# Later layers' weights prepared while the edge records are sent, and experts in seventeen groups of 125 rows

## The chip, the cores and the metric

The kernel runs on one core of a Trainium2 chip. The metric is the device time of one launch in microseconds, the median of several runs. All times below are microseconds (us) unless marked ns, and times inside a run are counted from the start of its span.

## The reference

Four graph layers and four feed-forward layers are applied in turn to x, 1250 nodes of 1024 numbers, each as x = x + layer(layernorm(x)). The graph has 20,000 edges. What matters here is which weights each layer needs, and in which form:

```python
x = x + attention(ln(x))     # L0_gnn: W_down 1024x256, Wl, Wr; softmax over the edges of a node
x = x + int8_ffn(ln(x))      # L0_ffn: W_in 1024x512 by columns, W_out 512x1024 by rows, rounded to 8 bits
x = x + relational(ln(x))    # L1_gnn: 8 relations, and a gate
x = x + ternary(ln(x))       # L1_ffn
x = x + attention_2(ln(x))   # L2_gnn
x = x + gated(ln(x))         # L2_ffn: w_gate, w_up 352x1024, w_down 1024x352, each row rounded to 8 bits
h = sigmoid(ln(x) @ wenc.T + benc)                               # L3_gnn: wenc 500x1024
x = x + (segment_sum((h @ conv)[src] * weight, dst) + h @ lin.T) @ wdec.T + bdec   # wdec 1024x500
top1 = argmax(ln(x) @ wr + br)                                   # L3_ffn: 8 experts
x = x + gate * (gelu(ln(x) @ w1[top1] + b1[top1]) @ w2[top1] + b2[top1])  # w1 1024x512, w2 512x1024
```

A weight that is written with .T above, or as rows that are rounded, has to be turned (transposed) or scaled once before the matrix products can use it.

## The kernel before

**Frame.** A node's row lies on one of 125 partitions (R), in one of 10 tiles (T). The program is a row of blocks; in a block each engine runs its own list of instructions, and a block ends when all its engines have come to its end. TensorE (PE) multiplies, VectorE (DVE) and ScalarE (ACT) work on tiles, GpSimd (POOL) issues indirect transfers, SyncE (SP) issues all the others. Most products are exact to about f32 by splitting each operand into a high and a low half and adding three products (`products_of_halves`).

**Sorting and sending.** `sort_edges` works out for each of the 20,000 edges its place in a table that is ordered by destination. Edges lie as 160 columns (EP) on 125 partitions. SP loads x (L96), then stores a blank table (L262) and waits for it. POOL then sends the records into the table, a column per indirect transfer (160 "sends", L278 in `Sending.run`); the last of them is followed by a load of the whole sorted table into `by_dst` (L283). The sends are spread over blocks by `SEND_CUTS`: 70 beside `normalize` (l0_norm), 40 beside the product with W_down (l0_down, `columns_product`, L678), 50 beside the product with Wl and Wr (l0_lr, `rows_product`, L611). The next block, the halves block (L1079), computes the linear part of the scores on VectorE (from L1086) and stores the tables that edges gather from; POOL loads `by_dst` a second time in it. Then the scoring block (L1151, first VectorE instruction L1306) gathers by `by_dst`.

**Weights of later layers.** In quantized_ffn VectorE finds the row maxima of W_out (L1811), their inverses, and scales and rounds it (L1818), between the last maximum of the hidden layer and its scale (L1612). `gated_ffn` begins with loads of three matrices (L960), VectorE rounds them (`quantize_rows`, from L981), TensorE turns them (`turn_matrices`, L723), a column of scales goes out to memory and comes back spread over partitions, and only then its `normalize` starts (L375). `convolution_layer` loads wenc, wdec, lin, conv and two biases beside its `normalize` (L410), turns three of them (L723) and starts the encoder product (L678).

**Experts.** The router assigns each row to an expert and orders the rows into groups of one expert each. `experts` runs 12 groups of 250 rows, each as two halves of 125. Per group SP loads w1 (2 MB), b1, w2 (2 MB), b2, and stores two results of 125 rows; POOL copies an index and gathers 125 rows twice; TensorE turns them (L3112), multiplies up and down (L295); ScalarE makes the high halves (L3156 for weights), VectorE the low ones (L3195) and adds the bias (L3212). Afterwards results are gathered back (L2997, L3000) and added to x.

Of the kernel before, what the change touches and what calls it, by code (L numbers as in the profile page):

```python
# [18 lines left out]
I32 = mybir.dt.int32  # L19
# [24 lines left out]
SEND_CUTS = (0, 70, 110, 160, 160)  # L44
# [41 lines left out]
def make_constants(nc, K, edge_inputs):  # L86

    with ExitStack() as st:
        sem = lambda n: semaphore(nc, st, n)
        ones_set, consts_set = sem("ones_set"), sem("consts_set")  # L90
        with nc.Block() as block:
            @block.sync
            def _(sp):
                for dst, src in edge_inputs:
                    sp.dma_start(dst, src).then_inc(K.edges_in, 16)
                sp.dma_start(K.X[:, :, :], K.x_dram.rearrange("(t p) d -> p t d", p=R)).then_inc(K.x_in, 16)  # L96

            @block.vector
            def _(dve):
                dve.memset(K.ones[:, :], 1.0).then_inc(ones_set, 1)  # L100
                dve.wait_ge(consts_set, 3)
                dve.tensor_copy(K.identb[:, :], K.ident[:, :])
                for h in range(4):
                    dve.tensor_copy(K.ident4b[:, h, :], K.ident[:, :])
# [14 lines left out]
def sort_edges(nc, K, key, pay, tile_node, table, name, beside=None):  # L119
# [5 lines left out]
    with ExitStack() as st:  # L125
# [19 lines left out]
        with nc.Block() as block:  # L145
            if beside is not None:
                @block.gpsimd
                def _(pool):
                    beside(pool)

            @block.vector
            def _(dve):
# [57 lines left out]
                for b in range(T):  # L210
# [4 lines left out]
                    if b:  # L215
# [11 lines left out]
                                         in1=tmp[:, :].unsqueeze(2), op0=ALU.mult, op1=ALU.add)  # L227
# [32 lines left out]
            def _(sp):  # L260
# [3 lines left out]
                sp.wait_ge(table_blank, 16)  # L264
# [735 lines left out]

def attention_layer(nc, K, I):
# [11 lines left out]
    with ExitStack() as st:  # L1013
# [4 lines left out]
        att, att_fifth, att_rest = sb("att", [128, HID]), sb("att_fifth", [128, HID]), sb("att_rest", [128, HID])  # L1018
# [7 lines left out]
        with ExitStack() as s2:  # L1026
# [7 lines left out]
            normalize(nc, K, XT, "l0_norm", rms=I["L0_gnn_rms_w"], beside=part(0), prefetch=[  # L1034
# [4 lines left out]
                (att[:, :], I["L0_gnn_att"].rearrange("h d -> (h d)").unsqueeze(0).broadcast_to([128, HID]), weights_in)])  # L1039
            columns_product(nc, "l0_down", [XT[:, :, :]], [w_down[:, :, :]], 128, 2,  # L1040
                            lambda act, m, c0, c1, p: act.activation(hT[:, m, c0:c1], p, ACT.Copy),
                            loaded=[(weights_in, 80)], beside=part(1))
# [4 lines left out]
            rows_product(nc, "l0_lr", [hT[:, :, :]], [w_lr[:, :, :]], 2 * HID, keep, beside=part(2))  # L1047


# [20 lines left out]
        with ExitStack() as s2:  # L1070
# [3 lines left out]
            with ExitStack() as s3:  # L1074
# [514 lines left out]
def quantized_ffn(nc, K, I):  # L1589
# [7 lines left out]
    with ExitStack() as st:  # L1597
# [4 lines left out]
        row_max, row_inv = sb("row_max", [128, FC]), sb("row_inv", [128, FC])  # L1602
# [14 lines left out]
        with ExitStack() as s2:  # L1617
# [6 lines left out]
            with ExitStack() as s3:  # L1624
# [3 lines left out]
                with nc.Block() as block:  # L1628
                    @block.sync
                    def _(sp):  # L1630
# [3 lines left out]
                        sp.dma_start(w_out[:, :, :], I["L0_ffn_W_out"].rearrange("(c p) n -> p c n", p=128)).then_inc(out_in, 16)  # L1634
# [54 lines left out]
            with ExitStack() as s3:  # L1689
# [13 lines left out]
                with nc.Block() as block:  # L1703
                    @block.vector
                    def _(dve):
# [105 lines left out]
                        dve.tensor_reduce(row_max[:, :], w_out[:, :, :], AX.X, ALU.max, apply_absolute_value=True)  # L1811
                        dve.drain()
                        dve.tensor_scalar(row_max[:, :], row_max[:, :], 1e-8, None, ALU.max)
                        dve.drain()
                        divide(dve, 127.0, row_max[:, :], row_inv[:, :], [temps[:, n, 0:FC] for n in range(6)])
                        dve.tensor_scalar(row_max[:, :], row_max[:, :], 1.0 / 127, None, ALU.mult)
                        for c in range(FC):
                            dve.tensor_scalar(w_out[:, c, :], w_out[:, c, :], row_inv[:, c:c + 1], ROUND, ALU.mult, ALU.add)  # L1818
                        dve.drain()
# [861 lines left out]
def gated_ffn(nc, K, I):  # L2681
# [3 lines left out]
    with ExitStack() as st:  # L2685
# [4 lines left out]
        m_g, m_u, m_d = sb("m_g", [FP, FC]), sb("m_u", [FP, FC]), sb("m_d", [128, KC])  # L2690
        clips = sb("clips", [128, 2])
# [4 lines left out]
        m_table = K.scratch("f2_m", [D, 1])  # L2696
        with ExitStack() as s2:
            sb2 = lambda n, s, d=F32: s2.enter_context(nc.sbuf_tensor(f"f2_{n}", s, d))
            w_g, w_u, w_d = sb2("w_g", [FP, FC, D]), sb2("w_u", [FP, FC, D]), sb2("w_d", [128, KC, F])
            q_g, q_u, q_d = (sb2("q_g", [FP, FC, D], BF16), sb2("q_u", [FP, FC, D], BF16), sb2("q_d", [128, KC, F], BF16))  # L2700
            inv = sb2("inv", [128, KC])
            transfers(nc, [(w_g[:, :, :], I["L2_ffn_w_gate"].rearrange("(c p) n -> p c n", p=FP)),
                           (w_u[:, :, :], I["L2_ffn_w_up"].rearrange("(c p) n -> p c n", p=FP)),
                           (w_d[:, :, :], I["L2_ffn_w_down"].rearrange("(c p) n -> p c n", p=128)),
                           (clips[:, 0:1], I["L2_ffn_clip_x"].unsqueeze(0).broadcast_to([128, 1])),
                           (clips[:, 1:2], I["L2_ffn_clip_down"].unsqueeze(0).broadcast_to([128, 1]))], "f2_w")

            def body(dve):
                for w, q, m, p in ((w_g, q_g, m_g, FP), (w_u, q_u, m_u, FP), (w_d, q_d, m_d, 128)):
                    n = w.shape[1]  # L2710
                    quantize_rows(dve, w[:, :, :], m[:, :], w[:, :, :], inv[0:p, 0:n])
                    dve.tensor_copy(q[:, :, :], w[:, :, :])
                    dve.tensor_scalar(m[:, :], m[:, :], 1.0 / 127, None, ALU.mult)
                    dve.drain()
            on_vector(nc, body)
# [585 lines left out]
```

## Time and profile before

| what | value |
|---|---|
| median of 3 runs | 4822.25 us (4816.63 to 4828.69) |
| the profiled execution's own time | 4818.03 us |
| its span, first to last instruction | 4816.2 us |
| mean granted TensorE clock | 0.845 of full speed |
| busy: TensorE, VectorE, ScalarE, POOL | 71%, 59%, 28%, 28% |

Busy shares are averages over the eight layers, which have different limits; what a change in one stage can be worth is read from that stage's own rows. The span ends 1.8 us short of the time. The profiled execution lies 4.2 us under the median.

### The profile page before, as it was taken

Reading aid. Unit: us, or ns where it says so; the run is one execution under the profiler, and the core shown is the slowest. Engines: PE = TensorE matmul, PEld = TensorE weight load, DVE = VectorE, ACT = ScalarE, POOL = GpSimd, SP = SyncE. Lnnn points to the kernel's source line nnn. Section 1 sums busy time; section 2 is a strip of 40 time slices with the busy share of each in tenths; the row PEclk is TensorE's granted clock in tenths of the full one; section 3 lists DMA queues with packets and bytes.
Section 4 is the critical chain, followed back from the end, with each engine's and each line's share of the span. In section 5 each row is a group of like instructions: output and inputs, shape, how many; then the busy total and the mean of one; then the engine's idle time right before and its main releaser. Section 6 shows DMA issues by size and latency. Waiting matters only on the chain. (4 is left out here: it accounts for less than half of the span.)

```text
span 4816.2 us, 53013 instructions
## 1 busy us (share of the span) xinstructions
PE 3416.2 (71%) x15494; PEld 2440.3 (51%) x15494; DVE 2850.0 (59%) x4872; ACT 1359.5 (28%) x2236; POOL 1328.0 (28%) x1371
## 2 busy tenths in 40 slices
PE   1417767722499999999998986689234978745883
PEld 1206656411377777777766743349222522345772
DVE  4039976666866675777789846537555157413552
ACT  1002200234222223766667821112021100113330
POOL 4746557100064531322244400000000057011101
PEclk8659967655799999999999998899665999957986
DMA  2027734200044544555545521101101057117663
GB/s 76 3 69 197 180 84 125 73 0 0 24 142 156 163 137 119 168 153 151 156 142 159 164 96 73 44 11 42 38 3 55 11 150 195 23 43 209 222 219 111
DMA packets 224033, 504.13 MB, mean 105 GB/s; under 512 B 58565, under 2 KB 72453, under 8 KB 222430
## 3 DMA queue, kind: packets, MB, share of 16 engines
q0 software_dynamic: 105936, 250.80, 19.4%
q1 hardware_dynamic: 117870, 250.46, 15.5%
q8 instruction: 123, 2.02, 0.2%
q14 instruction: 104, 0.85, 0.1%
HBM read 407.79 MB, written 93.12 MB: 104 GB/s over the span
## 5 line engine op out<-in xcount | busy, mean ns | idle before, releaser
L2123 PE MATMUL l_ps<-l_w_high,l_left_high 128*125 128x512 f32 x1600 | 658.6, 412 | 42.9 <-DVE l_left_low L2091 42.9
L2123 PE MATMUL l_ps<-l_w_low,l_left_high 128*125 128x512 f32 x1600 | 656.8, 411 | 0.0
L2123 PE MATMUL l_ps<-l_w_high,l_left_low 128*125 128x512 f32 x1600 | 655.4, 410 | 0.0
L2279 POOL DMA_INDIRECT l1s_g<-Y,by_dst x336 | 320.7, 954 | 585.6 <-DVE l1s_g_low L2335 517.6
L2123 PEld LDWEIGHTS l_ps<-l_w_high,l_left_high 128*125 128x125 f32 x1600 | 299.5, 187 | 127.9 <-issue 53.5
L2123 PEld LDWEIGHTS l_ps<-l_w_high,l_left_low 128*125 128x125 f32 x1600 | 299.4, 187 | 76.3 <-issue 0.8
L2123 PEld LDWEIGHTS l_ps<-l_w_low,l_left_high 128*125 128x125 f32 x1600 | 299.4, 187 | 73.7 <-issue 0.6
L2091 DVE TENSOR_TENSOR l_left_low<-l_XT,l_left_high 128x1000 fp32r<-128x1000 f32 x200 | 239.5, 1198 | 129.7 <-ACT l_left_high L2087 115.5
L2239 DVE TENSOR_SCALAR pairs_starts<-pairs_nodes,by_dst 128x250 bf16<-128x250 f16 x840 | 225.3, 302 | 138.3 <-PE pairs_ps L2215 133.0
L2083 ACT ACTIVATE l_out<-l_ps 125x512 f32<-125x512 f32 x180 | 107.2, 596 | 608.3 <-PE l_ps L2123 526.4
L2349 DVE TENSOR_TENSOR X<-X,l1s_ps 125x512 f32 x336 | 229.6, 683 | 75.6 <-PE l1s_ps L2318 47.6
L2335 DVE SCALAR_TENSOR_TENSOR l1s_g_low<-l1s_g,l_inv_edge,l1s_g_high 128x512 fp32r<-128x512 f32 x336 | 251.2, 748 | 30.5 <-ACT l1s_hot L2302 30.2
L2300 ACT ACTIVATE l1s_g_high<-l1s_g,l_inv_edge 128x512 fp32r<-128x512 f32 x336 | 239.5, 713 | 70.3 <-DMA l1s_g<-Y,by_dst 69.7
L762 POOL DMA_INDIRECT l_g<-H,by_dst x168 | 159.2, 948 | 317.4 <-issue 287.1
L2215 PE MATMUL pairs_ps<-pairs_starts,pairs_ends 128*125 128x250 bf16 x840 | 228.1, 272 | 12.1 <-DMA pairs_ends<-hot_table 11.3
L278 POOL DMA_INDIRECT dst_table<-pay_dst x160 | 191.9, 1200 | 108.1 <-issue 105.5
L2818 PE MATMUL l_sum_ps<-l_g,l_onehot 128*125 128x500 f32 x336 | 182.3, 626 | 50.4 <-issue 17.0
L484 POOL PARTITION_ALL_REDUCE f_x_max<-f_norm_most x1 | 1.3, 1343 | 773.8 <-DVE f_norm_most L451 773.8
L2087 ACT ACTIVATE l_left_high<-l_XT 128x1000 fp32r<-128x1000 f32 x200 | 207.6, 1039 | 8.9 <-PE l_ps L2123 8.6
L1157 POOL DMA_INDIRECT l_g<-xl_halves,by_dst x168 | 164.8, 981 | 136.8 <-issue 77.3
L1384 PE MATMUL l0b_acc_ps<-l0b_right,l0b_hot 128*125 128x256 f32 x336 | 169.3, 599 | 46.1 <-DVE l0b_right L1463 45.6
L1066 POOL DMA_INDIRECT l0b_g<-xl,by_dst x168 | 176.3, 1050 | 80.8 <-issue 47.8
(676 smaller groups left out, 7647.5 us busy)
## 6 DMA issues: line engine op xcount, KB each, us to landing
f_w<-in_L_ffn_w_dram SPq DMA_DIRECT2D x24, 2048.0 KB, 8.2
Y<-l_out SPq DMA_DIRECT2D x160, 250.0 KB
l_w<-in_L_gnn_weight_dram SPq DMA_DIRECT2D x128, 256.0 KB, 5.7
pairs_ends<-hot_table POOLq DMA_DIRECT2D x105, 250.0 KB, 4.8
f_results<-f_y SPq DMA_DIRECT2D x24, 500.0 KB
X<-in_x_dram SPq DMA_DIRECT2D x2, 5000.0 KB
l_gate_rows_in<-l_kept SPq DMA_DIRECT2D x10, 1000.0 KB
pair_count<-pairs_counts POOLq DMA_DIRECT2D x5, 1220.7 KB
```

Source lines behind the costliest of these rows:

```text
L278: pool.indirect_dma_start(self.table[:, :], bass.IndirectOffsetOnAxis(ap=self.pay[:, e, REC:REC + 1], axis=0), self.pay[:, e, 0:REC], None ...
L1066: pool.indirect_dma_start(g2[:, j % RING, :], None, xl, bass.IndirectOffsetOnAxis(ap=K.by_dst[:, j, SRC:SRC + 1], axis=0)).then_inc(gather ...
L2087: act.activation(left_high[:, n % 2, :, :], columns(n), ACT.Copy).then_inc(high_full, 1)
L2091: dve.tensor_tensor(left_low[:, n % 2, :, :], columns(n), left_high[:, n % 2, :, :].bitcast(F32), ALU.subtract).then_inc(left_full, 1)
L2123: last = pe.matmul(ps[u][:, :], a, b, start=m == 0, stop=m == len(todo) - 1)
L2215: pe.matmul(pair_ps[:, ds(b, 1), 0:WIDE].rearrange("p a c -> p (a c)"), ends[:, e % RING, u, :], starts[:, u, :], start=False, stop=False, ...
L2239: dve.tensor_scalar(starts[:, u, :], nodes[:, p * WIDE:(p + 1) * WIDE], rec[:, j, SRCF:SRCF + 1], None, ALU.is_equal).then_inc(built[u], 1)
L2279: pool.indirect_dma_start(g[:, s % GR, :], None, Y[v], bass.IndirectOffsetOnAxis(ap=K.by_dst[:, j, YROW:YROW + 1], axis=0)).then_inc(gathe ...
L2300: act.activation(g_high[:, s % HR, :], g[:, s % GR, :], ACT.Identity, scale=inv_edge[:, j, :])
L2335: dve.scalar_tensor_tensor(out=g_low[:, s % HR, :], in0=g[:, s % GR, :], scalar=inv_edge[:, s % NT, :], in1=g_high[:, s % HR, :].bitcast(F ...
L2349: dve.tensor_tensor(a, a, ps_sum[s % BANKS][:, :], ALU.add).then_inc(absorbed, 1)
L2818: return pe.matmul(ps[:, 0:M], onehot[:, u, :], g[:, u, :], start=True, stop=True)
```

## The change

It has two parts.

First, work on weights moves from later layers into the first stage, and the sends are spread differently. The load of x is issued behind the blank table; POOL starts sends inside the sorting block as soon as the blank table has landed and the places are written; a new block of the class `EarlyWeights` stands between l0_lr and the halves block. Its raw matrices are loaded beside l0_down (eight transfers) and l0_lr (W_out). In it VectorE rounds w_gate, w_up, W_out and w_down, TensorE turns wenc, lin and wdec (20 parts in f32) and w_gate, w_up and w_down (24 parts in bf16), ScalarE copies each part into a ring, and SP stores it into scratch tables in memory. 46 sends stand beside it. The later layers load these tables in place of the raw matrices.

Second, `experts` runs 17 groups of 125 rows, written out without a loop. Weights come in halves of 1 MB. The up product has the rows as the stationary operand and gives [125 x 512], which is copied to memory on the core and turned back by four transposes. The index copy on POOL is gone.

```diff
-SEND_CUTS = (0, 70, 110, 160, 160)
+SEND_CUTS = (0, 6, 44, 73, 89, 135, 160)
...
-                sp.dma_start(K.X[:, :, :], K.x_dram.rearrange("(t p) d -> p t d", p=R)).then_inc(K.x_in, 16)
...
                 @block.gpsimd
                 def _(pool):
+                    pool.wait_ge(table_blank, 16)
+                    pool.wait_ge(pos_ready, 1)
                     beside(pool)
...
-                sp.wait_ge(table_blank, 16)
+                sp.dma_start(K.X[:, :, :], K.x_dram.rearrange("(t p) d -> p t d", p=R)).then_inc(K.x_in, 16)
...
+class EarlyWeights:
...
+    def prepare(self, beside):
...
+                @block.gpsimd
+                def _(pool):
+                    beside(pool)
...
+                                for q in range(n):
+                                    last = pe.transpose(ps[j % 4][0:cp, q * rp:(q + 1) * rp], src[:, b + q, c * cp:(c + 1) * cp],
+                                                        ident[0:rp, 0:rp])
+                                last.then_inc(self.turned, 1)
...
+                    whole_rows(self.w_g, whole_g, K.f2_m_g[:, :], FP, self.g_in, self.g_ready)
+                    dve.drain()
+                    whole_rows(self.w_u, whole_u, K.f2_m_u[:, :], FP, self.u_in, self.u_ready)
+                    dve.drain()
+                    row_max = K.f0_row_max
+                    dve.wait_ge(self.out_in, 16)
...
+                    dve.wait_ge(self.turned, turned_g)
+                    whole_rows(self.w_d, whole_d, self.m_d[:, :], 128, self.d_in, self.d_ready).then_inc(self.scales_ready, 1)
...
-            rows_product(nc, "l0_lr", [hT[:, :, :]], [w_lr[:, :, :]], 2 * HID, keep, beside=part(2))
-
+            rows_product(nc, "l0_lr", [hT[:, :, :]], [w_lr[:, :, :]], 2 * HID, keep, beside=part(3), prefetch=early.last_loads())
+            early.prepare(part(4))
...
-                        send.run(pool, SEND_CUTS[3], SEND_CUTS[4])
+                        send.run(pool, SEND_CUTS[5], SEND_CUTS[6])
...
-                        for c in range(FC):
-                            dve.tensor_scalar(w_out[:, c, :], w_out[:, c, :], row_inv[:, c:c + 1], ROUND, ALU.mult, ALU.add)
...
-            on_vector(nc, body)
-            on_scalar(nc, lambda act: act.activation(clips[:, :], clips[:, :], ACT.Sigmoid))
-            turn_matrices(nc, K, "f2_turn", [(q_g[:, :, :], w_gT[:, :, :], 128), (q_u[:, :, :], w_uT[:, :, :], 128),
-                                             (q_d[:, :, :], w_dT[:, :, :], FP)])
...
+            normalize(nc, K, XT, "f2_norm", magnitude=x_max, prefetch=[
+                (flat(w_gT[:, :, :]), K.f2_w_gT, weights_in), (flat(w_uT[:, :, :]), K.f2_w_uT, weights_in),
...
+                    normalize(nc, K, XT, "l3_norm", prefetch=[
+                        (flat(w_encT[:, :, :]), K.l3_w_encT, enc_in),
+                        (b_enc[:, :], I["L3_gnn_benc"].rearrange("(c p) -> p c", p=MP), enc_in),
...
-    ROWS = 2 * R
-    GROUPS = -(-((N + NE * (ROWS - 1)) // ROWS) // 2) * 2
-    S = 2 * GROUPS
+    ROWS = R
+    GROUPS = (N + NE * (ROWS - 1)) // ROWS
+    S = GROUPS
...
+                for g in range(S):
+                    if g + 1 < S:
+                        after = of(g + 2) if g + 2 < S else None
+                        if after is not None:
+                            load_w1(g + 2, after)
+                        if g:
+                            store(g - 1)
+                        load_w2(g + 1, e)
...
+                for g in range(S):
+                    up(g)
+                    if g + 1 < S:
+                        turn_x(g + 1)
+                    turn_h(g)
+                    if g:
+                        down(g - 1)
+                down(S - 1)
```

On POOL, the first stage from the end of the constants to the scoring block, before (L278 are the sends, L58 clears the semaphores of a block that has ended, a BRANCH is the start or end of a block):

```order
L278 DMA dst_table<-pay_dst 21504x8 x70
L403 UNCONDITIONAL_BRANCH
L58 ISA x13
L665 UNCONDITIONAL_BRANCH
L278 DMA dst_table<-pay_dst 21504x8 x40
L663 UNCONDITIONAL_BRANCH
L58 ISA x2
L585 UNCONDITIONAL_BRANCH
L278 DMA dst_table<-pay_dst 21504x8 x50
L283 DMA by_dst<-dst_table 128x1344
```

and of the change, the last two of its six parts, behind 6, 38, 29 and 16 sends in four blocks ahead of them:

```order
L583 UNCONDITIONAL_BRANCH
L58 ISA x10
L1066 UNCONDITIONAL_BRANCH
L278 DMA dst_table<-pay_dst 21504x8 x46
L1065 UNCONDITIONAL_BRANCH
L58 ISA x28
L1234 UNCONDITIONAL_BRANCH
L278 DMA dst_table<-pay_dst 21504x8 x25
L283 DMA by_dst<-dst_table 128x1344
```

The three blocks that held sends have become six, and the second load of `by_dst` is gone.

On SP, one group of the experts' loop before (f_w is w1, then w2; f_b is b1, then b2):

```order
L3088 DMA f_w<-in_L_ffn_w_dram 128x8x512
L3089 ISA
L3089 DMA f_b<-in_L_ffn_b_dram 128x4x1
L3091 DMA f_w<-in_L_ffn_w_dram 128x4x1024
L3092 ISA
L3092 DMA f_b<-in_L_ffn_b_dram 125x1024
L3100 DMA f_results<-f_y 125x1024 x2
```

and of the change, one of its groups:

```order
L3188 DMA f_w<-in_L_ffn_w_dram 128x4x512
L3188 ISA
L3188 DMA f_w<-in_L_ffn_w_dram 128x4x512
L3203 DMA f_results<-f_y 125x1024
L3196 DMA f_w<-in_L_ffn_w_dram 128x2x1024 x2
L3198 ISA
L3198 DMA f_b<-in_L_ffn_b_dram 128x4x1
L3199 ISA
L3199 DMA f_b<-in_L_ffn_b_dram 125x1024
```

The bytes of weights in a group are the same, for half as many rows and one result; the store of a group's predecessor stands between the loads of w1 and w2.

## Rows read from the trace of the kernel before

**Rows 1.** The page's busy times and its row of the costliest groups for the sends
```profile
PE 3416.2 (71%) x15494; PEld 2440.3 (51%) x15494; DVE 2850.0 (59%) x4872; ACT 1359.5 (28%) x2236; POOL 1328.0 (28%) x1371
...
L278 POOL DMA_INDIRECT dst_table<-pay_dst x160 | 191.9, 1200 | 108.1 <-issue 105.5
```
**Rows 2.** Timeline of SP, 0 to 48 us: start us, duration us, what [idle before <-releaser]
```profile
2.32 0.34 SPq L96 DMA_DIRECT2D X<-in_x_dram  x1
5.35 26.54 SPq L262 DMA_DIRECT2D dst_table<-sort_dst_blank  x1
```
**Rows 3.** Timeline of POOL, 40 to 305 us
```profile
48.85 1.41 POOL L278 DMA_INDIRECT dst_table<-pay_dst  x1 [46.92 <-issue]
50.56 1.19 POOL L278 DMA_INDIRECT dst_table<-pay_dst  x1 [0.30 <-issue]
...
161.65 1.19 POOL L278 DMA_INDIRECT dst_table<-pay_dst  x1 [4.53 <-issue]
...
225.60 1.19 POOL L278 DMA_INDIRECT dst_table<-pay_dst  x1 [2.53 <-SPq L583]
...
300.74 1.19 POOL L278 DMA_INDIRECT dst_table<-pay_dst  x1 [0.30 <-issue]
```
**Rows 4.** Groups of instructions on POOL, 69.9 to 89.8 us: xcount | busy us, mean ns
```profile
L278 POOL DMA_INDIRECT dst_table<-pay_dst x13 | 17.3, 1331 | 4.0 <-issue 4.0
```
**Rows 5.** Timeline of VectorE, 28 to 350 us
```profile
30.50 0.44 DVE L226 SCALAR_TENSOR_TENSOR pay_dst<-sort_dst_pos,sort_dst_tmp 125x160 int32<-125x160 f32 x1
...
309.53 0.29 DVE L1086 TENSOR_SCALAR l_att_fifth<-l_att 128x256 f32<-128x256 f32 x1 [63.42 <-PEq L583]
...
346.80 0.06 DVE L1306 MEMSET l_minus_far<- 128x1 f32 x1 [9.41 <-PEq L1079]
```
**Rows 6.** Groups of instructions on TensorE, 47 to 300 us
```profile
L678 PE MATMUL l_down_ps<-l_XT,l_w_down 128*128 128x417 f32 (+1 forms) x96 | 36.6, 545 | 68.1 <-PEq L403 68.1
```
**Rows 7.** Timeline of VectorE, 1210 to 1240 us
```profile
1218.18 4.41 DVE L1811 TENSOR_REDUCE f_row_max<-f_w_out 128x4 f32<-128x4096 f32 x1
...
1231.02 0.15 DVE L1612 TENSOR_SCALAR f_h_max<-f_h_max 128x1 f32<-128x1 f32 x1
```
**Rows 8.** Timeline of VectorE, 3400 to 3500 us
```profile
3431.96 4.42 DVE L981 TENSOR_REDUCE f_m_g<-f_w_g 88x4 f32<-88x4096 f32 x1 [25.88 <-PEq L956]
...
3467.66 0.17 DVE L2713 TENSOR_SCALAR f_m_d<-f_m_d 128x8 f32<-128x8 f32 x1
...
3494.90 5.44 DVE L375 BATCH_NORM_STATS2 stats<-X 125x6 f32<-125x512 f32 x9 [16.61 <-PEq L956]
```
**Rows 9.** Timelines of SP and TensorE, 3670 to 3760 us
```profile
3715.40 7.09 SPq L410 DMA_DIRECT2D l_b_dec<-in_L_gnn_bdec_dram  x1
...
3729.71 5.02 PE L723 MATMUL l_turn_ps<-ident,l_hT 125*128 125x125 f32 x32 [18.30 <-DMA l_b_dec<-in_L_gnn_bdec_dram]
...
3743.57 16.68 PE L678 MATMUL l_enc_ps<-l_XT,l_w_encT 128*125 128x417 f32 x47 [1.92 <-PEq L713]
```
**Rows 10.** Stretches: us, busy of PE, PEld, DVE, ACT, POOL; PEclk, DMA share, GB/s
```profile
8.00:38.00 30.00, 1.41 (x5) 1.31 (x6) 24.07 (x76) 0.00 (x0) 0.00 (x0) 1.00 0.36 147
4343.20:4377.90 34.70, 3.83 (x16) 3.10 (x17) 7.02 (x6) 7.28 (x7) 8.44 (x12) 0.50 0.99 240
4377.90:4739.70 361.80, 317.75 (x1904) 282.78 (x1904) 173.65 (x126) 138.46 (x151) 33.56 (x36) 0.91 0.59 200
4505.00:4517.00 12.00, 8.42 (x65) 8.19 (x64) 3.25 (x4) 3.71 (x8) 2.34 (x2) 0.89 0.98 348
4526.00:4534.00 8.00, 8.00 (x54) 7.21 (x53) 3.21 (x2) 3.72 (x2) 0.00 (x0) 1.00 0.30 105
```
**Rows 11.** Groups of instructions on ScalarE and VectorE, 4343 to 4749 us
```profile
L3156 ACT ACTIVATE f_w_high<-f_w 128x2048 fp32r<-128x2048 f32 x48 | 89.2, 1910 | 142.5 <-PE f_down L295 72.6 <-DMA f_b<-in_L_ffn_b_dram 69.9
...
L3195 DVE TENSOR_TENSOR f_w_low<-f_w,f_w_high 128x2048 fp32r<-128x2048 f32 x48 | 107.9, 2289 | 60.0 <-ACT f_w_high L3156 60.0
```
**Rows 12.** Timeline of POOL, 4740 to 4750 us
```profile
4748.75 0.18 POOL L2997 COPY f_back_index<-f_place 125x1 int32<-125x1 int32 x1 [109.69 <-issue]
```

More of the change, by code:

```diff
@@ new lines, in up @@
+                def up(g):
+                    pe.wait_ge(x_full, g + 1)
+                    if g:
+                        pe.wait_ge(h_taken, g)
+                    for k in range(KC):
+                        if k % 4 == 0:
+                            pe.wait_ge(w1_split, 2 * g + k // 4 + 1)
+                        last = products_of_halves(pe, upper[:, :], [(x_high[:, k, :], x_low[:, k, :])],
+                                                  [(w1_high[:, k, :], w1_low[:, k, :])], start=k == 0, stop=k == KC - 1)
+                        if k % 4 == 3:
+                            last.then_inc(up_done, 1)
@@ new lines, in _ @@
+                top_w1(0, 0)
+                top_x(0)
+                top_w1(0, 1)
+                top_w2(0)
+                for g in range(S):
+                    act.wait_ge(up_done, 2 * g + 2)
+                    act.activation(h_rows[:, :], upper[:, :], ACT.Copy).then_inc(h_taken, 1)
+                    if g + 1 < S:
+                        top_w1(g + 1, 0)
+                        top_x(g + 1)
+                        top_w1(g + 1, 1)
+                    hidden(g)
+                    if g:
+                        top_w2(g)
@@ L3216, in _, with low_w, low_w1, low_w2 @@
-                groups(dve, first, body)
+                def low_w(g, q, w, high, low, top, split):
+                    part = halves_of(w, q)
+                    dve.wait_ge(top, 2 * g + q + 1)
+                    dve.tensor_tensor(low[:, part, :], w[:, part, :], high[:, part, :].bitcast(F32), ALU.subtract).then_inc(split, 1)
+                def low_w1(g, q):
+                    low_w(g, q, w1, w1_high, w1_low, w1_top, w1_split)
+                def low_w2(g):
+                    for q in range(2):
+                        low_w(g, q, w2, w2_high, w2_low, w2_top, w2_split)
@@ new lines, in low_x, with take @@
+                def low_x(g):
+                    dve.wait_ge(x_top, g + 1)
+                    for q in range(2):
+                        last = dve.tensor_tensor(x_low[:, 4 * q:4 * q + 4, :], turn[:, q, 0:4 * R].rearrange("p (c r) -> p c r", c=4),
+                                                 x_high[:, 4 * q:4 * q + 4, :].bitcast(F32), ALU.subtract)
+                    last.then_inc(x_full, 1)
+                def take(g):
+                    dve.wait_ge(down_done, 2 * g + 2)
+                    if g >= 2:
+                        dve.wait_ge(stored[g % 2], 16 * (g // 2))
+                    dve.tensor_tensor(y[:, g % 2, :], lower[:, :], b2[:, g % 2, :], ALU.add).then_inc(consumed, 1)
@@ new lines, in _ @@
+                low_w1(0, 0)
+                low_x(0)
+                low_w1(0, 1)
+                low_w2(0)
+                for g in range(S):
+                    if g + 1 < S:
+                        low_w1(g + 1, 0)
+                        low_x(g + 1)
+                        low_w1(g + 1, 1)
+                    dve.wait_ge(h_top, g + 1)
+                    dve.tensor_tensor(h_low[:, g % 2, :, :], hT[:, :, :], h_high[:, g % 2, :, :].bitcast(F32), ALU.subtract).then_inc(h_full, 1)
+                    if g:
+                        take(g - 1)
+                        low_w2(g)
@@ L3219 @@
+                take(S - 1)
 class Shared:
```

467 lines of the change are left out of this document (264 added, 203 removed).

## The prediction, made before the changed kernel was run

> **What bounds the kernel now.** I read the page first. No engine is busy all the time: TensorE leads with 3416.2 of 4816.2 us [rows 1], so the limit changes from stage to stage, and I went through the stages that the diff touches, each by the timeline of the engines that wait in it.
>
> *First stage.* The sends set its length. The profile books 160 of them at 1200 ns [rows 1], and one follows another after 1.19 + 0.30 = 1.49 us [rows 3]. They run from 48.85 to 300.74 + 1.19 = 301.93: 253.1 us, of which 160 x 1.49 = 238.4 is their own beat and 14.7 is lost. Two block changes cost 4.53 and 2.53 us of idle time where 0.30 is usual [rows 3], 6.5 together; 8.2 is left for short stalls and for disturbance by VectorE. Then the halves block runs alone, 309.53 to 346.80 [rows 5], 37.3 us in which no send is left to cover it. The sends begin late because SP's blank table is issued right behind the 5 MB of x (2.32 and 5.35, the second issue lasting 26.54 [rows 2]); VectorE had the places written at 30.50 + 0.44 = 30.94 [rows 5].
>
> *Later weights.* In quantized_ffn VectorE works on W_out from 1218.18 to 1231.02 with nobody beside it [rows 7]. In gated_ffn its norm starts at 3494.90; the layer's first VectorE instruction is at 3431.96 behind 25.88 idle, so the layer began at 3406.1 [rows 8]. In convolution_layer SP's last issue ends at 3715.40 + 7.09 = 3722.5, TensorE, idle for 18.30, starts the turns at 3729.71, and the encoder product starts at 3743.57 [rows 9].
>
> *Experts.* From the first load to the first up product 34.7 us, then 361.8 us for 12 groups, 30.15 each, with TensorE busy 317.75 of them [rows 10], then 9.0 until POOL can begin to gather back [rows 12]: 405.5 us. Two windows tell what happens within a group: while weights arrive the DMA share is 0.98 at 348 GB/s, while results of 125 rows go out it is 0.30 at 105 GB/s [rows 10]. 0.30 is about 5 of 16 engines. The x load, 125 rows too, shows 0.36 at 147 GB/s [rows 10]. So these five engines carry a sixteenth of the weights each, and all of b2, the results and part of the gathers; I count per 250 rows 12.5 for weights and b1 (4.19 MB at 348 GB/s is 12.1), 4.1 for b2 (0.51 MB at about 125 GB/s, an estimate between the two windows), 8.2 for two results and some 3.6 for two gathers: 28.4 of the 30.15. They are the bound as much as TensorE with 317.75 / 12 = 26.5.
>
> The Trainium skill states this rule in "DMA: Bandwidth & Descriptors", section "Why a DMA increments its semaphore by 16 and not by 1": a transfer is shared by the largest number up to 16 that divides its slowest dimension on both sides, which for 125 is 5. The shares of 0.30 and 0.36 agree. It speaks against smaller groups, since these do nothing about the five.
>
> **The change, part by part.**
>
> *Sends.* They can start at about 31.2 in place of 48.85. The beat stays: 238.4. Block changes are five: with 13 semaphores cleared one cost 4.53, with 2 it cost 2.53, so 2.17 + 0.18 each; for 7, 13, 2, 10 and 28 that is 3.4, 4.5, 2.5, 4.0 and 7.2, less 0.30 each 20.1. The 8.2 stays. New is VectorE's work beside 46 sends. In the norm 13 sends took 17.3 us, 1.8 more than 13 x 1.19, beside 8.9 us of VectorE rows [rows 4]; the 8.9 is the tile-wise scaling there. Prepare's VectorE work is about 48.7 us (12.8 for W_out [rows 7], 35.9 for the three matrices, 3431.96 to 3467.83 [rows 8]); priced alike it would be 9.8, but reductions and short operations are in it, so I take 5.5, ends 0 and 9.8. Last send: 31.2 + 238.4 + 20.1 + 8.2 + 5.5 = 303.4.
>
> "SBUF — State Buffer", in the part on the DVE-blocks-DMA trap, is a page of the Trainium skill that says more: while VectorE holds the shared port for a two-port operation, GpSimd cannot write descriptors at all. By it prepare would cost up to 48.7; the norm's 1.8 beside 8.9 is far from this, so the sum goes by the row.
>
> Cover: l0_down has 36.6 us of TensorE [rows 6] beside 29 sends of 43.2. Prepare's own chain is the 48.7 of VectorE, then turns, copies, stores and the scales' way, for which gated_ffn needed 27.1 (3467.83 to 3494.90): 75.8 at most against 46 x 1.49 + 5.5 = 74.0 of sends. The halves block's 37.3 stands beside 25 x 1.49 = 37.3 and the load of the table. From the last send's end to the next block it took 309.53 - 301.93 = 7.6, so scoring starts at 311.0 in place of 346.80: **-36**. Ends: -26 when prepare or l0_lr outlasts its sends by ten, -44 without stalls.
>
> *W_out*: 12.8 gone, less the wait for the all-reduce that was under it: **-12** (10 to 12.8). *gated_ffn*: 3494.90 - 3406.1 = 88.8, the loads that replace it lying beside its norm: **-88** (80 to 88.8). *convolution_layer*: without turns and waits the encoder could start at 3729.71 - 18.30 = 3711.4, 32 us earlier; but SP still issues transfers of 125 rows in the norm's block, and the block ends with the last issue. I take 3719.5, **-24** (18 to 30). Cover gone would cost the same sums back.
>
> *Experts.* Per group the weights stay at 12.5 and serve 125 rows; b2 4.1, one result 4.1, one gather 1.8: 22.5 on the five engines. Ends 20.9 (the faster rate for 125 rows, shorter gather) and 24.0 (22.5 by the 28.4 to 30.15 of before). TensorE needs 26.5 / 2 = 13.2, VectorE 173.65 / 24 = 7.2 plus half its weight work again (4 x 2.289 = 9.2 per group [rows 11]), about 12; neither binds. From first load to first up product some 25 (first half 1 MB, no index copy), 16 x 22.5 = 360, 17 for the last group, 9.0 to the end: 411 against 405.5: **+5** (-30 to +30 with ends of entry and tail).
>
> Sum: -36 - 12 - 88 - 24 + 5 = -155. The profiled execution took 4818.03, 1.8 more than its span and 4.2 less than the median 4822.25; 4818.0 - 155 = 4663, on the median's scale **4667**.
>
> **The rivals.**
>
> (a) *The five engines don't bind.* If small transfers slip between the weights, a group is as long as its weights with a little more, about 16.5: 25 + 16 x 16.5 + 17 + 9 = 315, 96 less than counted, 4571. For it: before, the bytes of a group would allow it at full share; against: the shares of 0.30 in stretches where results go out.
>
> (b) *Prepare outlasts its sends, or its VectorE work stops them.* Every us past the slack of nearly nothing shifts scoring. With 33 late (transposes waiting for ring slots, or sends stopped for most of the 48.7) the gain in the first stage is 3, in all 4700. For it: 44 stores in one block; against: 75.8 already holds the whole chain of gated_ffn one after the other.
>
> (c) *Slower.* Each weight half has one buffer, so load, high half and low half could run one after the other: 3.0 + 2 for landing, 1.91 and 2.289 [rows 11], 9.1 a half, 36.4 a group, 16 x (36.4 - 22.5) = +222, 4889. The point of decision is a group of 22.5 + 155 / 16 = 32.2. Against it: four halves have four buffers, and before overlapped whole matrices.
>
> (d) *TensorE falls to its lower level.* It is busy 13.2 of 22.5; the entry shows a granted clock of 0.50, the groups 0.91 [rows 10]. At 1.2 GHz a group takes 25.4 of TensorE, 16 x 2.9 = +46, 4713.
>
> **How the numbers follow.** My forecast 0.68, (a) 0.10, (b) 0.12, (c) 0.03, (d) 0.07. The range 4622 to 4710 holds the forecast with the ends of its terms (experts -30, first stage -8, convolution -6; experts +30, first stage +10) and (b). A measurement of this kernel tells about 0.3% (14 us) from no change. All but (c) are faster by more: 0.96, within 0.01, slower 0.03.
>
> **What would show it.** First send near 31, last near 302, first scoring instruction near 311; norm of gated_ffn starting right behind the layer before; the encoder product some 24 us nearer to its norm; expert groups 22.5 apart with TensorE waiting for weights whose five engines are full, and a stage about as long as before. A group of 16 to 17 or over 25 us, or a prepare block much over 76 us, would make the forecast wrong.

## The result and the profile after

The changed kernel took 4707.92 us (median of 4 runs, 4705.90 to 4713.77); before took 4825.47 over 4 runs. The ratio is 0.9761, 95% interval 0.9743 to 0.9779: faster by 117.6 us where 155 was forecast. The profiled execution took 4709.79 with a span of 4708.0, 108.2 under the span of before [rows 1]; stages are compared between these two executions.

Where the 108.2 went is read from the same places in both traces:

| place | before | after | gain there, forecast | measured |
|---|---|---|---|---|
| first scoring instruction of VectorE | 346.80 | 341.31 | 36 | 5.5 |
| W_out in quantized_ffn: last maximum to the scale | 12.9 | 0.7 | 12 | 12.2 |
| start of gated_ffn to its norm | 88.8 | 0.3 | 88 | 88.5 |
| encoder product, counted from the start of its norm | 63.0 | 32.6 | 24 | 30.4 |
| experts, first load to gathering back | 405.5 | 439.2 | -5 | -33.7 |

The five rows sum to 102.9; stages that nobody edited were 5.3 shorter in all between the two executions, with differences of up to 6.7 in either direction on the way. The encoder row is counted from SP's first load in the block of the norm, at 3680.61 before and 3574.66 after. Two rows miss, the first by 30.5 and the last by 28.7.

The three middle rows first: VectorE around W_out, VectorE in gated_ffn, TensorE in convolution_layer (timelines of after; they answer to [rows 7 to 9]).

```profile
1205.95 0.16 DVE L1963 TENSOR_REDUCE f_most<-f_h_tops 128x1 f32<-128x3 f32 x1
1206.67 0.15 DVE L1766 TENSOR_SCALAR f_h_max<-f_h_max 128x1 f32<-128x1 f32 x1 [0.56 <-POOL f_h_max L1973]
...
3388.64 11.96 DVE L375 BATCH_NORM_STATS2 stats<-X 125x6 f32<-125x512 f32 x20 [0.31 <-PEq L2691]
...
3607.28 53.06 PE L678 MATMUL l_enc_ps<-l_XT,l_w_encT 128*125 128x417 f32 x151 [1.58 <-PEq L403]
```

Nothing but 0.56 us for the all-reduce stands between the two rows of W_out. The norm of gated_ffn starts right behind the layer before it, and the encoder product right behind its norm's block. This work is gone from where it stood.

Now the first stage. Timeline of POOL after, a row for each block's first send, some of those that took long, one that did not beside VectorE's reduction, and the last (it answers to [rows 3]):

```profile
31.87 1.53 POOL L278 DMA_INDIRECT dst_table<-pay_dst  x1 [29.91 <-issue]
...
46.98 1.18 POOL L278 DMA_INDIRECT dst_table<-pay_dst  x1 [6.01 <-issue]
...
109.53 1.19 POOL L278 DMA_INDIRECT dst_table<-pay_dst  x1 [5.08 <-issue]
...
165.03 1.19 POOL L278 DMA_INDIRECT dst_table<-pay_dst  x1 [12.55 <-SPq L583]
...
192.34 1.19 POOL L278 DMA_INDIRECT dst_table<-pay_dst  x1 [3.75 <-issue]
...
202.99 2.84 POOL L278 DMA_INDIRECT dst_table<-pay_dst  x1 [0.30 <-issue]
...
269.58 1.18 POOL L278 DMA_INDIRECT dst_table<-pay_dst  x1 [13.70 <-issue]
...
284.44 1.75 POOL L278 DMA_INDIRECT dst_table<-pay_dst  x1 [4.72 <-issue]
...
289.48 2.88 POOL L278 DMA_INDIRECT dst_table<-pay_dst  x1 [0.30 <-issue]
...
301.03 1.18 POOL L278 DMA_INDIRECT dst_table<-pay_dst  x1 [0.30 <-issue]
...
305.77 4.33 POOL L278 DMA_INDIRECT dst_table<-pay_dst  x1 [0.31 <-issue]
...
331.29 1.19 POOL L278 DMA_INDIRECT dst_table<-pay_dst  x1 [0.30 <-issue]
```

The first send is at 31.87, as forecast (31.2), and the beat is 1.49 still. But the last one ends at 332.48 in place of 303.4. Three places hold most of the difference: 12.55 idle ahead of 165.03 (behind l0_down), 13.70 idle ahead of 269.58 in the middle of prepare's sends, and the last 25 sends, which take 48.0 us (284.44 to 332.48) in place of 37.3, one of them 4.33 for itself. SP and VectorE beside them:

```profile
111.60 24.76 SPq L698 DMA_DIRECT2D early_dec<-in_L_gnn_wdec_dram  x1
...
156.38 7.34 SPq L698 DMA_DIRECT2D f_clips<-in_L_ffn_clip_down_dram  x1
164.11 0.38 SPq L632 DMA_DIRECT2D l_XT<-in_L_ffn_W_out_dram  x1
...
252.13 0.43 SPq L1148 DMA_DIRECT2D f_m<-early_m_d  x1
...
202.30 2.47 DVE L1109 CAST l_XT<-X 88x4096 bf16<-88x4096 f32 x1
...
288.48 2.82 DVE L1255 TENSOR_TENSOR l_left_halves<-l_LR,l_left_halves 125x2560 fp32r<-125x2560 f32 x1
...
299.75 2.82 DVE L1262 TENSOR_REDUCE l_e_self<-l_work 125x40 f32<-125x2560 f32 x1
...
302.89 6.86 DVE L1268 COPY l_sel<-ident4b 32x4000 bf16<-32x4000 bf16 x3
341.31 0.06 DVE L1460 MEMSET l_minus_far<- 128x1 f32 x1 [31.56 <-PEq L1233]
```

SP's issues beside l0_down queue up: one lasts 24.76 us, the last ends at 163.72, eleven us behind the block's last send (152.5). In the halves block four VectorE operations of 2.82 us with two inputs (288.48 to 299.67) stand beside sends of 2.43 to 2.88, each of which ends 1.05 to 1.06 us behind the operation beside it, and the copies, 6.86 in all, beside sends of 2.95 and 4.33; the send that lies within the reduction of 2.82 took 1.18. The scoring instruction waited 31.56 us for the block to end: VectorE is done at 309.75, and the rest of the sends keep their beat.

Experts: the stage's edges on SP and POOL, then ScalarE's group for the hidden layer, then three stretches (columns as in [rows 10]):

```profile
4202.78 1.02 SPq L3188 DMA_DIRECT2D f_w<-in_L_ffn_w_dram  x2
...
4641.99 0.19 POOL L3111 COPY f_back_index<-f_place 125x1 int32<-125x1 int32 x1 [135.07 <-issue]
...
L3314 ACT ACTIVATE f_hT<-f_h_turn,f_b 128x125 f32<-128x125 f32 x68 | 19.3, 367 | 209.5 <-issue 194.3 <-DMA f_b<-in_L_ffn_b_dram 15.2
...
4240.00:4630.00 390.00, 241.99 (x968) 193.30 (x969) 190.30 (x129) 167.19 (x196) 14.43 (x12) 0.78 0.76 226
4423.00:4427.00 4.00, 4.00 (x18) 3.17 (x18) 3.19 (x3) 0.00 (x0) 0.00 (x0) 0.97 0.98 339
4435.00:4439.00 4.00, 0.00 (x0) 0.00 (x0) 1.89 (x3) 3.67 (x7) 0.00 (x0) 0.73 0.58 190
```

A group takes 23.8 us (w1 loads at 4256.57 and 4566.30 are 13 groups apart). ScalarE waits 209.5 us in all ahead of its hidden layer. TensorE is idle more than a third of the time, the DMA share is 0.76, and swings within a group between 0.98 and 0.58.

### The profile page after: what moved, and what is told of

Read it like the earlier page. It is cut to its first block and busy times, and to the rows that moved or that the text cites. A ratio compares the mean times of both kernels' runs of the same rounds, so it can differ in the third digit from the quotient of the medians.

```text
span 4708.0 us, 51272 instructions
## 1 busy us (share of the span) xinstructions
PE 3358.4 (71%) x14594; PEld 2364.9 (50%) x14594; DVE 2857.3 (61%) x4831; ACT 1414.2 (30%) x2329; POOL 1322.1 (28%) x1339
## 5 line engine op out<-in xcount | busy, mean ns | idle before, releaser
L278 POOL DMA_INDIRECT dst_table<-pay_dst x160 | 208.2, 1301 | 122.3 <-issue 109.8
L2932 PE MATMUL l_sum_ps<-l_g,l_onehot 128*125 128x500 f32 x336 | 182.6, 627 | 45.8 <-issue 25.4
## 6 DMA issues: line engine op xcount, KB each, us to landing
f_w<-in_L_ffn_w_dram SPq DMA_DIRECT2D x68, 1024.0 KB, 10.7
```

Source lines behind the costliest of these rows:

```text
L278: pool.indirect_dma_start(self.table[:, :], bass.IndirectOffsetOnAxis(ap=self.pay[:, e, REC:REC + 1], axis=0), self.pay[:, e, 0:REC], None ...
L2932: return pe.matmul(ps[:, 0:M], onehot[:, u, :], g[:, u, :], start=True, stop=True)
```

## Experiments

All ratios below are against the kernel before, run on the same chip in turns; absolute medians of before differ by up to 0.3% from chip to chip, so ratios are compared, not microseconds. Two of the eleven kernels were run once only, for their traces.

**The experts: a ring of waits, or full engines?** In the changed kernel the biases of the next group are issued last, behind w2, and ScalarE's hidden layer waits for them: 9 us from one hidden layer to that issue, then 14 to 17 until they land. So I first held that a group is this ring. Its rival was the five engines of the prediction.

```diff
-        b1, b2 = sb("b1", [128, 2, FC]), sb("b2", [R, 2, D])
+        b1, b2 = sb("b1", [128, 3, FC]), sb("b2", [R, 3, D])
...
                             store(g - 1)
+                        if after is not None:
+                            load_b(g + 2, after)
                         load_w2(g + 1, e)
```

> The changed kernel with the experts' biases in a ring of three, issued one group earlier (behind the result store, ahead of w2). Theory of the loop: a group of the changed kernel (23.8 us) is a ring of waits, namely hidden layer, add, result store, w2, biases at the end of the queue, next hidden layer, in which the biases take 14 to 17 us to land. With the biases early the next ring is the one through w2 (some 19 to 20 us a group): experts about 60 us shorter, total about 4645. Rival, the five engines are full: the same bytes go through them, a group stays at 22.5 or more, total no lower than about 4687.

Measured: 4688.59 us, ratio 0.9740 (0.9721 to 0.9758); against 0.9761 for the changed kernel that is no difference that the intervals separate. The stage took 431.9 us, a group still 23.8 (w1 loads at 4304.05 and 4542.39, ten apart). ScalarE's groups of weights (w2) and hidden layer, 4250 to 4540 us, and that stretch:

```profile
L3303 ACT ACTIVATE f_w_high<-f_w 128x2048 fp32r<-128x2048 f32 x24 | 45.8, 1910 | 131.7 <-DMA f_w<-in_L_ffn_w_dram 131.7
...
L3320 ACT ACTIVATE f_hT<-f_h_turn,f_b 128x125 f32<-128x125 f32 x48 | 13.4, 368 | 0.0
...
4250.00:4540.00 290.00, 178.93 (x730) 141.95 (x729) 144.44 (x97) 130.69 (x147) 14.44 (x12) 0.80 0.80 240
```

The wait is gone from the hidden layer (0.0) and stands ahead of w2's halves, 131.7 us for their transfer. The share is 0.80, as in the same stretch of the changed kernel. As the limit of the changed kernel the ring falls: a wait that is taken away comes back at the next transfer. The packets recorded in the two traces speak for its rival: within this stretch of 290 us fewer than five were in flight for 3.1 us in the changed kernel and for 3.5 here, and five or six for 42.6 and 58.2. That fits five engines that hardly ever stop beside others that do, though a packet does not name its engine.

The second run leaves the waits as they are and moves b2 and the results, 125 rows each, as 112 and 13 rows:

```diff
-                    sp.dma_start(b2[:, g % 2, :], I["L3_ffn_b2"][ds(e, 1)].broadcast_to([R, D])).then_inc(bias_in[g % 2], 16)
+                    for p0, p1 in ((0, 112), (112, R)):
+                        sp.dma_start(b2[p0:p1, g % 2, :], I["L3_ffn_b2"][ds(e, 1)].broadcast_to([p1 - p0, D])).then_inc(bias_in[g % 2], 16)
...
-                    sp.dma_start(results[g * R:(g + 1) * R, :], y[:, g % 2, :]).then_inc(stored[g % 2], 16)
+                    for p0, p1 in ((0, 112), (112, R)):
+                        sp.dma_start(results[g * R + p0:g * R + p1, :], y[p0:p1, g % 2, :]).then_inc(stored[g % 2], 16)
```

> The changed kernel with b2 and the results of the experts moved as 112 and 13 rows in place of 125. Theory of the five engines: these transfers leave the five engines, a group falls from 23.8 to 16 to 18 us, the stage gets 90 us shorter or more, total about 4615. Theory of the loop: only the landing of b2 gets shorter, by 3 to 4 us a group, total about 4650. If the 125 rows don't matter: 4708.

Measured: 4635.06 us, ratio 0.9631 (0.9614 to 0.9648), stage 368.1 us, a group 19.6. That is 4.2 less per group, short of what the five engines promised (16 to 18) and near to what the loop did (3 to 4 less), so this run alone would not decide; the run before it does. Both together:

> Both edits in the experts: biases a group ahead, and 112 and 13 rows. With the five engines relieved, the ring through the biases should be the next limit (a group of 19.6 us in the run with the split alone, where weights need 12.5): a group of 16 to 18, total about 4600. If something else limits now (the ring through w2, or the engines), no change against 4635.

Measured: 4617.04 us, ratio 0.9562 (0.9546 to 0.9578), stage 346.4 us, a group 18.9. The same stretch of the two runs:

```profile
4250.00:4540.00 290.00, 212.16 (x889) 169.80 (x888) 174.33 (x117) 151.24 (x176) 14.70 (x11) 0.85 0.90 282
...
4250.00:4540.00 290.00, 226.06 (x949) 178.61 (x948) 186.93 (x124) 166.97 (x188) 18.36 (x12) 0.88 0.99 296
```

The share rises from 0.80 to 0.90 and 0.99, and the time with five or six packets in flight falls to 10.6 and 0.5 us of the 290. So the five engines were the bound, and the ring through the biases was the next one: with the engines relieved, the edit that had been worth nothing is worth 0.7%. Now all sixteen are full, at 296 GB/s; a group stops at 18.9, above the 16 to 18 that were expected.

**Are smaller groups worth anything?** The experts of before in the changed kernel, without and with the same split:

```diff
-    ROWS = R
-    GROUPS = (N + NE * (ROWS - 1)) // ROWS
-    S = GROUPS
+    ROWS = 2 * R
+    GROUPS = -(-((N + NE * (ROWS - 1)) // ROWS) // 2) * 2
+    S = 2 * GROUPS
...
```

> The changed kernel with the experts of before (12 groups of 250 rows, and the router's group size). If the expert part costs what the two traces say (439.2 against 405.5 us), the total falls by about 33, to 4675; if the stages before it pay for a part of that difference, by less.

Measured: 4669.61 us, ratio 0.9708 (0.9688 to 0.9729): with the experts of before the rest of the change is worth 2.9%, and the new experts take some 0.5% of it back, 26 us, near to the 33.7 of the traces.

> The changed kernel with the experts of before (12 groups of 250 rows) and the split of b2 and results into 112 and 13 rows. If the five engines bound those groups too, a group falls from 30.15 to about 27 (TensorE needs 26.5), the stage from 402 to about 365, the total from 4670 to about 4632. If they are bound by TensorE alone: no change from 4670.

Measured: 4678.24 us, ratio 0.9690 (0.9674 to 0.9707), stage 402.4 us. Timeline of SP, w1 loads of three groups, and the stretch:

```profile
4363.70 0.42 SPq L3202 DMA_DIRECT2D f_w<-in_L_ffn_w_dram  x1
...
4394.35 0.41 SPq L3202 DMA_DIRECT2D f_w<-in_L_ffn_w_dram  x1
...
4423.46 0.42 SPq L3202 DMA_DIRECT2D f_w<-in_L_ffn_w_dram  x1
...
4250.00:4540.00 290.00, 254.24 (x1503) 225.35 (x1502) 144.69 (x107) 115.66 (x126) 33.52 (x36) 0.90 0.64 215
```

A group stays at about 30; the split does nothing here, with a share of 0.64 and TensorE busy for 254.24 of 290. So the groups of 250 were not bound by the five engines, contrary to what I had read from [rows 10]; the groups of 125 were. With the split and early biases 17 groups take 346.4 where 12 with the split take 402.4; the 12 were not run with early biases.

**The first stage: where do POOL's idle times come from?** The idle time within a block stands at its fortieth send: before the change at sends 40, 110 and 150, which are the fortieth of their blocks, 2.4 us each; after it at 129, the fortieth of prepare's block, 13.70. First, cuts without a fortieth:

```diff
-SEND_CUTS = (0, 6, 44, 73, 89, 135, 160)
+SEND_CUTS = (0, 6, 44, 81, 97, 136, 160)
```

> The changed kernel with the sends cut as 6, 38, 37, 16, 39, 24: no block has a fortieth send, and l0_down has eight more. Theory: the idle 13.7 us come at the fortieth send of a block (before the change 2.4 us came there three times), whatever goes on beside it, and are gone; the 12.55 idle behind l0_down fall to about 3. Then prepare ends by its own last store, and scoring starts about 10 us earlier than at 341.3, total about 4698. Rival, the stall belongs to the stores at the end of prepare that fill the queues: it stays at 250 to 270 us, at another send, total about 4700 to 4708 too, so the place of the stall decides.

Measured: 4699.69 us, ratio 0.9767 (0.9747 to 0.9788), the same as the changed kernel; scoring at 335.82, 5.5 earlier. POOL at the last long send of prepare and the first of the halves block:

```profile
250.47 2.42 POOL L278 DMA_INDIRECT dst_table<-pay_dst  x1 [0.30 <-issue]
...
280.55 1.75 POOL L278 DMA_INDIRECT dst_table<-pay_dst  x1 [15.74 <-issue]
```

No idle time is left inside the block, but 15.74 stand ahead of the next one: the block now ends by the landing of prepare's last store. Behind l0_down, where some 3 us of idle time were expected, 9.41 stayed. Then 41 sends beside the norm and 26 beside l0_down:

```diff
-SEND_CUTS = (0, 6, 44, 73, 89, 135, 160)
+SEND_CUTS = (0, 6, 47, 73, 89, 135, 160)
```

> The changed kernel with 41 sends beside the norm and 26 beside l0_down (38 and 29). Theory of the fortieth send: a stall appears at the fortieth of the norm's block, about 2.4 us since few transfers run there, and the one in prepare stays at its fortieth, 10 us or more. Rival, the stall comes with the stores at the end of prepare or after a number of sends in all (129): none in the norm. Total within 5 us of the changed kernel.

Measured, one run: 4710.13 us. The fortieth of the norm and that of prepare:

```profile
108.85 1.19 POOL L278 DMA_INDIRECT dst_table<-pay_dst  x1 [2.40 <-issue]
...
274.18 1.19 POOL L278 DMA_INDIRECT dst_table<-pay_dst  x1 [14.05 <-issue]
```

A stall has appeared at the fortieth send of the norm, 2.40 us, though it is the 46th in all; so the place counts from the block's start. In prepare it lasts 14.05. What makes it long there? SP has just stored w_down's scales as 1024 single numbers, at 252.13, and the list of transfers between 250 and 272 us of the changed kernel gives them 16.1 us to land:

```profile
f_m<-early_m_d SPq DMA_DIRECT2D x1, 4.0 KB, 16.1
```

So the scales were turned on TensorE and stored as 8 rows:

```diff
+                    pe.wait_ge(self.scales_ready, 1)
+                    pe.transpose(ps_f[0][0:8, 0:128], self.m_d[:, :], K.ident[:, :]).then_inc(self.m_turned, 1)
...
-                        sp.dma_start(K.f2_m_table.rearrange("(c p) a -> p (c a)", p=128), self.m_d[:, :]).then_inc(self.scales_out, 16)
+                    sp.dma_start(K.f2_m_table.rearrange("(c p) a -> c (p a)", p=128), self.m_turn[:, :]).then_inc(self.scales_out, 16)
```

> The changed kernel, where the column of w_down's scales is turned on TensorE and stored as 8 rows of 128 numbers, in place of 1024 single numbers. Theory: the fortieth send of prepare's block waits for the code behind it, and that for the store of single numbers (issued 252.1, landing 16.1 us later); so the idle 13.70 us fall to about 2.4, as at the fortieth sends before the change, scoring starts about 11 us earlier (330), total about 4697. Rival, the wait belongs to the sends themselves or to W_out's 2 MB: it stays at 10 us or more, total 4708.

Measured: 4703.41 us, ratio 0.9756 (0.9737 to 0.9776), in the total not separated from the changed kernel. POOL at the fortieth send, VectorE at scoring:

```profile
260.70 1.19 POOL L278 DMA_INDIRECT dst_table<-pay_dst  x1 [4.75 <-issue]
...
332.35 0.06 DVE L1465 MEMSET l_minus_far<- 128x1 f32 x1 [31.50 <-PEq L1238]
```

The stall fell from 13.70 to 4.75 and scoring came 9.0 earlier. So it is the store of single numbers that made most of the short stall long; what the 2.35 above the usual 2.40 are is not shown. What the fortieth send waits for by itself stays open: the profile says only "issue". That it is the code behind it would fit a count from the block's start, but no transfer of instructions stands in those stretches, and convolution_layer issues 168 gathers in one block without such a stall, so this is argued, not shown.

Next the 12.55 behind l0_down. The loads of wenc and lin and prepare's stores were split like the experts' transfers, on top of their split:

```diff
+                *[(self.lin[a:b], by_chunk("L3_gnn_lin_weight", self.MP)[a:b], self.lin_in) for a, b in ((0, 112), (112, self.MP))],
...
-                                sp.dma_start(dst[:, col:col + n * rp], ring[0:cp, i % slots, 0:n * rp]).then_inc(stored[i % slots], 16)
+                                for a, b2 in (((0, 112), (112, cp)) if cp == MP else ((0, cp // 2), (cp // 2, cp))):
+                                    sp.dma_start(dst[a:b2, col:col + n * rp], ring[a:b2, i % slots, 0:n * rp]).then_inc(stored[i % slots], 16)
```

> The run with 112 and 13 rows in the experts (4635), and the same split for the loads of wenc and lin beside l0_down and for the stores of prepare. Theory: SP's issues beside l0_down wait for the five engines, and hold the block 10 us past its last send; with the split the idle 12.55 us fall to 3 to 5, prepare's f32 stores no longer hold the transposes, total about 4622 (scoring at about 328 in place of 341.3). Rival: the block waits for something else (code, or the product), and the idle time stays: 4633.

Measured: 4639.49 us, ratio 0.9605 (0.9589 to 0.9621) against 0.9631 (0.9614 to 0.9648) of the run with the split in the experts alone, which the intervals do not separate. Scoring came at 337.64 where about 328 was expected. POOL's two places, and SP's issues:

```profile
159.39 1.19 POOL L278 DMA_INDIRECT dst_table<-pay_dst  x1 [5.98 <-SPq L583]
...
265.99 1.19 POOL L278 DMA_INDIRECT dst_table<-pay_dst  x1 [15.72 <-issue]
...
115.99 15.66 SPq L698 DMA_DIRECT2D early_w_u<-in_L_ffn_w_up_dram  x1
...
147.28 0.43 SPq L698 DMA_DIRECT2D f_clips<-in_L_ffn_clip_down_dram  x1
```

SP is done at 147.71 in place of 163.72, before the block's last send, and the idle time fell from 12.55 to 5.98: the loads on five engines had held the block, in the changed kernel by SP's queue. SP's queue is not the whole of it. In the run with cuts of 39 the sends beside l0_down and SP's last issue both ended at 164.6, and the next block still started its sends at 174.05; what held it there the profile does not say. The stall in prepare stayed, at 15.72, with the scales still stored as single numbers.

Last the halves block: all of its 25 sends beside prepare instead.

```diff
-SEND_CUTS = (0, 6, 44, 73, 89, 135, 160)
+SEND_CUTS = (0, 6, 44, 73, 89, 160, 160)
```

> The changed kernel with all of the last 71 sends beside prepare and none in the halves block. The 25 sends that move then stand beside little VectorE work and take 1.49 us each (37) in place of the 48.0 they took in the halves block; but the halves block has no cover for its 37 us. Theory: the prepare block's sends end at about 317, scoring starts at about 360, total about 4728. If sends are slow beside the halves for another reason than VectorE (queues, the table), the moved 25 stay at 1.9 us each.

Measured, one run: 4735.28 us. POOL at prepare's fortieth and last send, and VectorE at scoring:

```profile
270.68 1.19 POOL L278 DMA_INDIRECT dst_table<-pay_dst  x1 [14.04 <-issue]
...
316.92 1.19 POOL L278 DMA_INDIRECT dst_table<-pay_dst  x1 [0.30 <-issue]
...
364.97 0.06 DVE L1460 MEMSET l_minus_far<- 128x1 f32 x1 [9.65 <-PEq L1233]
```

From 270.68 to 316.92 + 1.19 are 32 sends in 47.4 us, 1.48 each, where VectorE has nothing left to do; in the halves block 25 took 48.0. So VectorE makes them slow there, and the block without them is bare: scoring at 364.97.

**All that gained, in one.** The experts' two edits, the splits and the scales turned, as above, and other cuts:

```diff
-SEND_CUTS = (0, 6, 44, 73, 89, 135, 160)
+SEND_CUTS = (0, 6, 45, 79, 95, 134, 160)
```

> All edits that gained, in one: biases a group ahead and transfers of 112 and 13 rows in the experts, the same split in the first stage, the scales turned, and sends cut as 6, 39, 34, 16, 39, 26, so that no block has a fortieth. Experts as in the run with both edits there (ratio 0.956), first stage shorter by the sums of its parts: 12.55 to about 5 behind l0_down, 13.70 to nothing: scoring at about 322 in place of 341.3, some 18 us less than the run with both expert edits, about 4600. If the halves block with its 26 sends beside VectorE is what holds: only 8 less.

Measured: 4601.84 us, ratio 0.9546 (0.9525 to 0.9566), the fastest of all, if by less than the intervals separate from 0.9562. Scoring at 324.47:

```profile
166.17 1.19 POOL L278 DMA_INDIRECT dst_table<-pay_dst  x1 [3.98 <-SPq L583]
...
266.24 1.61 POOL L278 DMA_INDIRECT dst_table<-pay_dst  x1 [9.24 <-issue]
...
314.44 1.19 POOL L278 DMA_INDIRECT dst_table<-pay_dst  x1 [0.30 <-issue]
...
324.47 0.06 DVE L1466 MEMSET l_minus_far<- 128x1 f32 x1 [33.06 <-PEq L1239]
```

9.24 idle ahead of the halves block are left (prepare's last stores, issued at 254, land after its sends), and 26 sends of 49.4 us in the block with VectorE's work.

## Why the prediction missed, step by step

The sign, and the three terms of the moved weights, held: 12.2, 88.5 and 30.4 against 12, 88 and 24, the last just past the upper end of its 18 to 30. The total is near the range's upper end, because two terms failed: the first stage, 5.5 for 36, by the three steps that follow, and the experts.

*"The 8.2 stays."* It did not. I took the short stalls of before as a constant of the sends; they are one stall per block at its fortieth send, and in the new block that send meets a store that makes it 13.70. The cuts showed the place, the turned scales the cause: 13.70 in place of 2.4, some 11 us.

*"New is VectorE's work beside 46 sends."* Prepare's 46 sends took 87.4 us, 68.5 by the beat and 13.4 by the stall, which leaves 5.5, what I had taken. That is luck: 4.5 of it are three sends of 2.84, 2.84 and 2.42 beside the three casts, while beside the scaling rows, by which I had priced it all, a send took 1.24. And the 25 sends beside the halves block were counted at the bare beat, although that block was in the trace as 28 us of large VectorE operations (309.53 to 337.4, then 9.41 idle [rows 5]): 10.7 us. Here the Trainium skill's "SBUF — State Buffer" was the better guide than my row. Its section "SBUF: two separate sides" tells of an exclusive lock between VectorE and GpSimd also for VectorE operations with two inputs from the core's memory, against a GpSimd operation that reads that memory, and a send reads its places from there (`pay_dst`). Sends of 2.43 to 2.88 beside operations of 2.82 agree; the scaling rows by which I had priced it, with one such input each, made 1.33 of 1.19 [rows 4]. One row of a mild kind was carried over to operations of another.

*"Cover: l0_down has 36.6 us of TensorE beside 29 sends of 43.2."* I compared TensorE with the sends and left out SP, to which the change gives eight new loads in that block. With 125 rows on five engines they took until 163.72: 10 us, of which the run with the split took back 6.6.

Three smaller differences sum to little: block changes ahead of the norm and l0_down cost 6.01 and 5.08 in place of 3.4 and 4.5, that ahead of the halves block less than forecast (4.72 against 7.2), and blocks with under forty sends saved stalls. So rival (b)'s number came about, a first stage that gains next to nothing, but not its mechanism: prepare did not outlast its sends, whose last ended 11 us behind the landing of the scales.

*"22.5 on the five engines."* The mechanism held, the size was off: 23.8 a group, as the upper end of 24.0 had it, which came from scaling by the 28.4 to 30.15 of before; 16 x 1.3 = 21 us, and 7 more at the stage's ends. Which of the group's transfers took the 1.3 no run splits. That scaling was right by chance only. The run with 250-row groups and the split showed that there the engines were not the bound at all; so 28.4 against 30.15 was two limits side by side, and I had no proof from before which one ruled. Rival (a) had the point by the other end: without the five engines the stage falls below that of before, to 346.4, though not to 315, since all sixteen then fill up at 18.9 a group (biases a group ahead included). Rival (d) came in part and cost nothing that shows: the granted clock of the groups was 0.78 in place of 0.91, but TensorE, busy 241.99 of 390 us or 14.8 a group, did not bind (its 25.4 is a slip too: 13.2 at 0.91 makes 24.0 at 0.50). Rival (c)'s 36.4 a group is far from 23.8.

## What to carry to other kernels

Work that is hidden under a chain must be checked against every engine and queue of the block, SP's issues above all, and what runs beside the chain's next blocks must be priced by operations of the same kind. A tile of 125 partitions is better moved as 112 and 13 rows where transfers are the bound, and only there; and a wait that vanishes without a gain tells that another stands behind it, so remove both before judging either.

## What the runs showed of the hardware

The 112 and 13 rows agree with the rule of the Trainium skill's "DMA: Bandwidth & Descriptors" that the prediction cites, by which 112 rows are shared by 16 engines and 13 rows by 13: the same bytes went from a share of 0.80 to 0.90 with nothing else changed, and a group from 23.8 to 19.6 us. A store of 1024 single numbers, 4 KB in all, took 16.1 us to land and held up POOL's queue for 9 us; as 8 rows it left 4.75 of the stall's 13.70. A send that VectorE's operation with two inputs holds up ends about 1.05 us behind that operation; beside a reduction of the same length it keeps its 1.18. And in each of the blocks with forty sends or more the fortieth came behind 2.4 us of idle time or more, wherever the block stood; the gathers of convolution_layer, 168 in one block, show nothing like it.
